# Lattice taps turned by transpose-mode matmuls with a full identity

### What does this kernel compute?

```python
def _cell(w, bias, ins):                      # w: (48, 48, 3, 3), out channel first
    if len(ins) < 3:
        ins = ins + [zeros]                   # missing inputs are zero
    x = jnp.concatenate(ins, axis=1)
    y = conv_general_dilated(x, w, padding='SAME')
    y = relu(y + bias[None, :, None, None])
    return jnp.split(y, 3, axis=1)            # right, up, down

for col in range(4):
    for row in range(4):
        if col == 0:
            ins = [x] if row == 0 else [outs[row - 1][-1]]
        elif row == 0:
            ins = [outs[row][0], outs[row + 1][1]]
        elif row == 3:
            ins = [outs[row][0], outs[row - 1][-1]]
        else:
            ins = [outs[row][0], outs[row + 1][1], outs[row - 1][-1]]
        outs[row] = _cell(W[col, row], b[col, row], ins)
lattice = outs[-1][0]

x = x + lattice(_gn(x))
x = x + circular_conv(_gn(x), L1_conv_weight)     # 3 x 3, wrapping
x = x + kan_conv(_gn(x), spline and base weights)
x = x + conv(_gn(x), combinator) + bias
```

### What does the change do?

The raw weights of the cells, of the two single convolutions, `IDF` and `G` move into one tile. Each tap of a cell is turned by one matmul in transpose mode, with 66 strided columns of that tile as the stationary operand (fewer are wanted; those past the cell's own belong to the neighbours in the tile) and the whole 48-column identity as the moving one. What is written past the wanted columns is overwritten by the next tap or left unread. The raw weights come in with the wanted output groups first, by three loads of 16 rows for cells 0, 4, 8, 12, 13 and 14, and by one as before for the rest. As the stationary slices reach into their neighbours, TensorE now waits ahead of its first turn for `single_loaded` and `const_loaded` as well, and the loads of `RAW_ONE` wait for a memset.

```diff
+RAW_COLUMNS = KC * TAPS
+ONE_COLUMNS = C * TAPS
+TURN_ROWS = 66
...
-        RAW = [sb(f"RAW{i}", [NG * C, NG * C * 9]) for i in range(2)]
-        RAW_ONE = [sb(f"RAW_ONE{i}", [C, C * 9]) for i in range(2)]
+        TAP_TILE = sb("TAP_TILE", [P, 2 * RAW_COLUMNS + 2 * ONE_COLUMNS + KC + P])
+        RAW_AT = (0, RAW_COLUMNS + 2 * ONE_COLUMNS)
+        RAW = [TAP_TILE[0:KC, at:at + RAW_COLUMNS] for at in RAW_AT]
+        ONES = TAP_TILE[0:KC, RAW_COLUMNS:RAW_COLUMNS + 2 * ONE_COLUMNS]
+        RAW_ONE = [ONES[0:C, i * ONE_COLUMNS:(i + 1) * ONE_COLUMNS] for i in range(2)]
...
-        G = sb("G", [P, P])
+        G = TAP_TILE[:, 2 * RAW_COLUMNS + 2 * ONE_COLUMNS + KC:2 * RAW_COLUMNS + 2 * ONE_COLUMNS + KC + P]
...
-        IDF = sb("IDF", [NG * C, NG * C])
+        IDF = TAP_TILE[0:KC, 2 * RAW_COLUMNS + 2 * ONE_COLUMNS:2 * RAW_COLUMNS + 2 * ONE_COLUMNS + KC]
...
+        def raw_loads(k):
+
+            src = l0w[k // 4, k % 4].rearrange("(g c) i k d -> g c (i k d)", c=C)
+            groups = [g for g, _, _ in cells[k].outs]
+            groups += [g for g in range(NG) if g not in groups]
+            if groups == list(range(NG)):
+                yield RAW[k % 2], src.rearrange("g c f -> (g c) f")
+            else:
+                for n, g in enumerate(groups):
+                    yield RAW[k % 2][n * C:(n + 1) * C], src[g]
...
             def load_taps(k):
 
-                sp.dma_start(RAW[k % 2][:, :], l0w[k // 4, k % 4].rearrange("o i k d -> o (i k d)"))\
-                  .then_inc(raw_loaded[k % 2], 16)
-
+                for dst, src in raw_loads(k):
+                    sp.dma_start(dst, src).then_inc(raw_loaded[k % 2], 16)
+
+            sp.wait_ge(raw_clear, 1)
             sp.dma_start(RAW_ONE[0][:, :], l1w.rearrange("o i k d -> o (i k d)")).then_inc(single_loaded, 16)
...
+            pool.memset(ONES, 0.0).then_inc(raw_clear, 1)
             pool.memset(TWOS[:, :], 2.0)
...
-            act.dma_start(RAW[0][:, :], l0w[0, 0].rearrange("o i k d -> o (i k d)")).then_inc(raw_loaded[0], 16)
+            for dst, src in raw_loads(0):
+                act.dma_start(dst, src).then_inc(raw_loaded[0], 16)
             act.dma_start(IDF[:, :], consts[0:NG * C, P:P + NG * C]).then_inc(idf_loaded, 16)
...
             pe.wait_ge(idf_loaded, 16)
+            pe.wait_ge(single_loaded, 32)
+            pe.wait_ge(const_loaded, 32)
...
-                    pe.wait_ge(raw_loaded[k % 2], 16 * (k // 2 + 1))
-                    raw = RAW[k % 2][:, :].rearrange("o (i t) -> o t i", t=TAPS)
-                    groups = [g for g, _, _ in cell.outs]
-                    step = groups[1] - groups[0] if cell.m > 1 else 1
-                    pick = IDF[:, :].rearrange("o (g c) -> o g c", c=C)[:, groups[0]:groups[-1] + 1:step]
-                    for q in range(TAPS):
-                        ky, kx = divmod(q, K3)
+                    pe.wait_ge(raw_loaded[k % 2], raw_after[k])
+                    for at in range(TAPS):
+                        x, y = divmod(at, K3)
+                        tap = (2 - y) * K3 + (x if cell.m == 3 else 2 - x)
+                        at_tap = RAW_AT[k % 2] + tap
+                        rows = TAP_TILE[0:KC, at_tap:at_tap + TURN_ROWS * TAPS:TAPS]
                         if cell.m == 3:
-                            to = view.rearrange("p (x o) f -> p x o f", o=3)[:, kx, :, (2 - ky) * C:(3 - ky) * C]
-                        elif cell.m == 2:
-                            to = view[:, 2 - kx, (2 - ky) * HALO:(3 - ky) * HALO]
+                            to = TR_BANK[0:TURN_ROWS, x * TAPS * C:(x + 1) * TAPS * C]\
+                                .rearrange("p (o f) -> p o f", o=3)[:, :, y * C:(y + 1) * C]
                         else:
-                            to = view[:, 2 - kx, (2 - ky) * C:(3 - ky) * C]
-                        last = nc.tensor.matmul(to, raw[:, q, 0:cell.n_in * C], pick, start=True, stop=True)
+                            to = TR_BANK[0:TURN_ROWS, at * cell.m * C:(at * cell.m + NG) * C]
+                        last = nc.tensor.matmul(to, rows, IDF[:, :], start=True, stop=True, is_transpose=True)
```

More of the change, by code:

```diff
@@ L349, in build @@
         single_loaded = sem("single_loaded")
+        raw_clear = sem("raw_clear")
         kan_loaded = sem("kan_loaded")
@@ L539, in build @@
             loads_after.append(loaded[halves_before[s] % SLOTS_K])
+        def raw_loads(k):
[7 more added lines that the diff above has]
+                    yield RAW[k % 2][n * C:(n + 1) * C], src[g]
+        raw_after = {k: sum(dma_total(raw_loads(j)) for j in range(k % 2, k + 1, 2)) for k in range(NC)}
         def taps_shape(name):
@@ L1109, in _ @@
             act.dma_start(G[:, :], consts[:, 0:P]).then_inc(const_loaded, 16)
-            act.dma_start(RAW[1][:, :], l0w[0, 1].rearrange("o i k d -> o (i k d)")).then_inc(raw_loaded[1], 16)
+            for dst, src in raw_loads(1):
+                act.dma_start(dst, src).then_inc(raw_loaded[1], 16)
             act.dma_start(BN_IN[:, :], l0b.rearrange("a r (g c) -> (a r g) c", c=C)).then_inc(bias_loaded, 16)
@@ L1662, in turn @@
                 elif name in ("circular", "conv"):
-                    pe.wait_ge(single_loaded, 32)
                     raw = RAW_ONE[0][:, :].rearrange("o (c t) -> o t c", t=TAPS) if name == "circular" \
```

### What did one profiled run look like?

One profiled execution on the slowest core, in us unless ns is written; L12 is line 12 of the kernel. 1 busy time (PEld: TensorE's weight loads), 2 busy tenths in 40 slices (PEclk: granted clock), 3 DMA queues, 4 the chain that ended last, 5 costly groups with the idle time before them and its releaser, 6 DMA issues.

```text
span 1275.4 us, 15041 instructions
## 1 busy us (share of the span) xinstructions
PE 1189.7 (93%) x5184; PEld 884.3 (69%) x5184; DVE 762.7 (60%) x967; ACT 675.0 (53%) x737; POOL 377.7 (30%) x544
## 2 busy tenths in 40 slices
PE   3888999999999999989999999998999987999995
PEld 2655677766666677766666677876777766777773
DVE  6798952455656522336554652226655789899952
ACT  1667854434544434444444543444434789789821
POOL 6221333235421012402113203633233542103212
PEclk9898999999999999999999999999999998999998
DMA  5899999999999967889989988988799414677773
GB/s 148 236 234 247 294 254 266 192 158 207 201 203 188 222 180 211 217 183 223 202 203 180 193 226 209 243 212 218 197 203 198 59 31 72 102 115 112 123 125 57
DMA packets 104687, 234.22 MB, mean 184 GB/s; under 512 B 36884, under 2 KB 49764, under 8 KB 96164
## 3 DMA queue, kind: packets, MB, share of 16 engines
q1 hardware_dynamic: 82624, 181.90, 66.1%
q0 software_dynamic: 15808, 24.31, 10.6%
q10 hardware_dynamic: 6180, 27.06, 6.7%
HBM read 124.15 MB, written 85.75 MB: 165 GB/s over the span
## 4 chain that ended last, share of the span: by engine, by line
PE 51%; SPq 19%; DVE 10%; DMA 10%; issue 5%; ACT 4%; POOL 0%; DVEq 0%; ACTq 0%; POOLq 0%
PE PB L1727 43%; SPq L807 15%; PE PB L1696 7%; DMA S<-lattice 4%; DMA lattice<-S 4%; SPq L786 2%; DMA F<-F 2%; ACT F L1141 2%; DVE S L1577 1%; DVE S L1564 1%; DVE S L1570 1%; DVE F L1557 1%; SPq L838 1%; PE PB L1687 1%; DVE F L1470 1%
## 5 line engine op out<-in xcount | busy, mean ns | idle before, releaser
L1727 PE MATMUL PB<-F,WA 128*96 128x512 f32 (+1 forms) x3792 | 916.9, 403 | 32.2 <-DVE F L1470 13.9
L1727 PEld LDWEIGHTS PB<-F,WA 128*96 128x96 f32 (+1 forms) x3792 | 662.7, 176 | 277.5 <-ACT F L1141 19.9
L1141 ACT ACTIVATE F<-S 128x2116 fp32r<-128x2116 f32 (+4 forms) x160 | 261.5, 1634 | 206.0 <-DMA S<-lattice 81.7
L1152 ACT ACTIVATE S<-PB,BIAS 96x512 f32<-96x512 f32 (+1 forms) x320 | 211.7, 683 | 294.5 <-PE PB L1727 292.3
L1458 DVE TENSOR_TENSOR F<-S,F 128x1089 fp32r<-128x1089 f32 (+2 forms) x80 | 121.4, 1518 | 184.2 <-ACT F L1141 183.3
L1460 DVE TENSOR_TENSOR F<-S,F 128x1058 fp32r<-128x1058 f32 x64 | 80.8, 1263 | 187.1 <-ACT F L1141 186.7
L1470 DVE CAST F<-F 64x528 fp32r<-64x528 f32 (+4 forms) x304 | 180.2, 642 | 3.5
L905 POOL DMA_DIRECT2D WA<-taps x76 | 56.5, 746 | 365.8 <-ACT S L1152 326.0
L1696 PE MATMUL PB<-F,WA 128*128 128x512 f32 x576 | 147.5, 414 | 14.0 <-DVE F L1557 14.0
L1696 PEld LDWEIGHTS PB<-F,WA 128*128 128x128 f32 x576 | 112.5, 197 | 43.3 <-issue 14.7
L1461 DVE TENSOR_TENSOR F<-S,F 64x1058 fp32r<-64x1058 f32 x64 | 82.1, 1282 | 0.0
(11 more groups left out here) (130 smaller groups left out, 738.9 us busy)
## 6 DMA issues: line engine op xcount, KB each, us to landing
S<-lattice SPq DMA_DIRECT2D x448, 66.1 KB, 4.9
lattice<-S SPq DMA_DIRECT2D x32, 817.5 KB, 6.0
S<-lattice SPq DMA_DIRECT2D x160, 136.1 KB, 3.5
S<-lattice SPq DMA_DIRECT2D x72, 272.5 KB, 5.0
lattice<-S SPq DMA_DIRECT2D x52, 272.5 KB, 4.0
lattice<-S ACTq DMA_DIRECT2D x48, 272.5 KB, 4.7
lattice<-S ACTq DMA_DIRECT2D x16, 817.5 KB, 7.0
S<-lattice SPq DMA_DIRECT2D x160, 70.1 KB, 3.6
```

Source lines behind the costliest of these rows:

```text
L1141: act.activation(piece_view(s, h, 0), raw_view(s, h), ACT.Copy).then_inc(hi_ready, 1)
L1152: act.activation(wide(to[:, at:at + TS])[:, :, 0:RX], pixels(RING_BANK[n % SLOTS_O][0:cell.rows, :]), ACT.Relu, bias=BIAS[0:cell.rows, k:k ...
L1727: last = nc.tensor.matmul(bank, WA[0:rows, first:first + cell.rows], wide(FZ[0:rows, i % SLOTS_F, base:base + TS])[:, :, 0:RX], start=j == ...
```

### How long did it take before?

| | |
|---|---|
| median of 3 runs | 1272.43 us |
| span of the profiled execution | 1275.4 us |
| PE busy | 1189.7 us (93%) |
| PEld busy | 884.3 us (69%) |
| DVE busy | 762.7 us (60%) |
| ACT busy | 675.0 us (53%) |
| POOL busy | 377.7 us (30%) |
| chain that ended last | PE 51%, SP's queue 19%, DVE 10%, DMA 10%, issue 5%, ACT 4% |
| turn of a lattice cell's taps, line 1687 | 1% of the chain |

### Did it help?

The kernel needs nearly the same time, 0.34% less.

The changed kernel took 1270.59 us (median of 20 runs) against 1273.28 us for the kernel before, timed beside it in 20 runs. The ratio is 0.9966, with a 95% interval of 0.995 to 0.9982: 4.3 us faster, between 2.3 and 6.4. The medians lie 2.7 us apart and the means 3.7; the text goes by the ratio and its interval, which hold both. The forecast was 1274 us and no change, a little on the slow side.

A forecast was written before the change was run, and what follows sets the result against it. The prediction followed the chain that ended last, touched at the start and in the turns inside the steps. From 1272.4 us, plus 4.5 (start), plus 1 (loads), minus 4 (turns) gave 1273.9; it predicted 1274 us, range 1266 to 1282.

The forecast's parts named there:

- the price of a turn: Turns inside the steps: 1.2 us each at 66 columns, 0.6 us less for five, nothing for three; 4 us saved taken.
- the late start: Kernel start: cell 0's turn also waits for single weights and constants, starting 4.2 to 4.9 us later; 4.5 us added.
- which turns count: Inside the steps from 165 us on: eight turns on the chain, five of about 1.78 us and three of about 1.23.
- the extra loads on SyncE's queue: First columns, where SyncE's queue is on the chain too: extra loads of raw weights cost about 1 us.
- two passes for each fp32 tap in transpose mode: Turns inside the steps: 2.4 us each, eight lose 6.6 us, about 1284.5 us with the start; chance of slower 0.33.
- faster needed turns well under 0.6 us: Turns inside the steps well under 0.6 us, or start delay taken up by queues' slack up to 310 us; faster 0.22.

### Why the prediction missed the gain

The main cause of the outcome: a cell's turn in transpose mode takes one record for each tap instead of two, and 0.68 us instead of 1.23 or 1.78 us, and between 324 and 840 us, where TensorE has almost no idle time (3.5 us), the traces show it come off in full. Eight turns lie from there on and save 0.55 + 1.10 + 1.09 + 0.55 + 0.53 + 1.06 + 1.07 + 0.53 = 6.5 us. With the tile, the loads and the waits of the change but plain turns, the kernel took 1.0049 of the time before; with transpose mode 0.9966. The difference is 10.6 us, give or take some 3.7, so transpose mode alone turns a slower kernel into a faster one. That all 6.5 us reach the end is worked out from the traces; the turns behind 324 us were not changed alone.

**The step that failed: the price of a turn.** The forecast was 1.5 us slower, and it missed the sign, though the time lay well inside its range. It read 99 ns a record for 48 stationary columns and 68 for 32, drew the line on to 133 ns for 66 columns, and so had a turn of 1.2 us, no gain for the 32-column cells and 3 us in all, raised to 4 by a guess. The turn took 0.68 us. That alone, put into the forecast's own sum, saves 5 x 1.10 + 3 x 0.55 = 7.2 us instead of 4 and makes it 4.5 + 1 - 7.2 = 1.7 us faster. Halving the records was right; carrying the price of a column over to another mode was wrong. In transpose mode 66 columns took 75 ns and 48 columns 60 ns, so 18 columns cost 15 ns, 0.83 ns each, where in plain fp32 mode 16 columns cost 31 ns, 1.9 ns each. Compared at 48 columns a tap costs 60 ns instead of two records of 99. By the entry on the xbus under Terms in TensorE: Matmul & The Clock Gate of the Trainium skill, transpose mode is four times faster for fp32; the rows have 3.3 times at 48 columns (1.78 against 0.54 us) and 2.6 times as the kernel uses it, since it loads 66.

**Right: the late start, and that it carries.** The first turn now waits for G and the single weights, which was put at 4.2 to 4.9 us; it started 4.8 us later, and the first step 4.6 us later. With the two waits alone added to the kernel before, it was 3.3 us slower (0.4 to 6.2), and with a further 11.9 us of delay at the start the end came 15.5 us later, give or take 3 (4 executions). The two traces alone would have misled here: they are level again at 324 us. Single traces differ by a few us on the way there, as times do at the end (1270 to 1280 us for the kernel before): the changed kernel with 48 instead of 66 stationary columns, so with shorter turns, came to the same place at 326.39 us, 2.3 us later. So one pair can't show a delay of 4.6 us being taken up.

**Partly wrong: which turns count.** The forecast took eight turns "on the chain" from 165 us on. One of them, at 167 us, lay in the stretch that SyncE's queue and the transfers pace. With each of the six early turns made four times over, 9.9 us were added on TensorE and the end moved by 2.3 us, give or take 2.8; so between none and half of it arrived. The turn at 840 us, left out of the forecast, belongs in the list. As to the size of the gain, this was small beside the price of a turn: the early turns save 3.5 us on TensorE, of which by that run some 0.8 may arrive, at most 1.8.

**Not resolved: the extra loads on SyncE's queue**, put at 1 us. The kernel with them, the tile and the waits but plain turns measured 1.0049, the one with the waits alone 1.0026. That is 2.9 us more for the tile and the loads together, but the intervals overlap, so nothing and several us are both open.

**The rival that did not come:** two passes for each fp32 tap in transpose mode, 2.4 us a turn and 1284.5 us. The trace has 9 records to a turn, not 18.

**The sum with measured terms:** 4.6 for the start, less 6.5 for the late turns, less 0.8 for the early ones, is 2.7 us faster, with the extra loads taken as nothing, which no run shows. The measured 4.3 us lies between 2.3 and 6.4, so the sum fits, near the edge; 1.6 us are left that no run here resolves, and more if the loads cost anything. The difference between plain turns and transpose mode, 10.6 us give or take 3.7, is likewise above the 7.3 of the two turn terms, and within its interval. The forecast had 4.5 + 1 - 4 = 1.5 us slower. Of the 4.2 us between the two sums 3.3 are the turns and 1 the loads, and the start gives 0.1 back. The forecast also said that faster needed turns well under 0.6 us; with 0.68 us the kernel was faster.

What was not tried: placing the added waits so that the first turn starts at 6.0 us as before. The run that moved them started that turn at 8.5 us, as the identity came later behind the split loads, and showed no gain that its interval can hold apart from none.

### What carries over to other kernels?

A price for each column belongs to its mode: before a change of mode, give the new price a range down to well below the old one, and see whether the sign of the sum hangs on it. Then ask of each place where the time changes whether that engine paces there: here 12 us at the start cost 15 (give or take 3), 10 us on TensorE in a stretch where a queue is as close to the limit cost 2 (give or take 3), and 6 us behind it came off the traces in full. When two terms of a few us oppose each other, exaggerate each alone: a late start of 4.6 us could hardly be told from nothing, one of 12 more stood well clear, and the enlarged early turns showed that at most half of their time arrives.

### What did the runs show of the hardware?

- fp32 in transpose mode, 48 rows: 75 ns a tap with 66 stationary columns and 60 ns with 48, at a column step of 9 elements, with one record each. Plain fp32 matmuls on the same data have two records of 99 ns (48 columns) or 68 ns (32).
- At 48 stationary columns the cost of a plain turn hardly depends on the moving ones: 1.78 us with 48 moving and 1.74 with 16. At 16 stationary columns it does: 0.95 us with 48 moving and 0.76 with 32 (the kernel before, at 49.43 and 84.06 us of its timeline).
- After a stall of about 3.5 us near 555 us the granted clock of the next 20 us was 1.00 in the profile of before and 0.85 in that of after, and 56 matmuls took 13.52 or 16.00 us. The lower level, 0.50, lasted from 555 us to past 560 us in the latter and is missing in the former. Nearly equal idle time, different clock: 2.5 us by which single profiles can differ, and the kernel before with nothing but two more waits at its start showed 0.91 there.
